# Contiguous stationary operands in the Walsh-Hadamard steps, with the gather of a step split between ScalarE and VectorE

**Trace summary.** The page is one execution under the profiler, slowest core; times in us unless marked ns, Lnnn a source line. Parts: engine busy times, 40 slices in busy tenths (PEclk is TensorE's granted clock), DMA queues, the critical chain, the costliest instruction groups (busy, mean ns, idle before and its releaser), DMA issues.

```text
span 914.8 us, 19510 instructions; the slowest of 8 cores (901.6 to 914.8 us)
## 1 busy us (share of the span) xinstructions
PE 781.9 (85%) x8340; PEld 650.1 (71%) x8340; DVE 507.9 (56%) x694; ACT 574.4 (63%) x691; POOL 298.1 (33%) x196
## 2 busy tenths in 40 slices
PE   2877975418969998999999999877997999999996
PEld 0335454314329988999999996227996999999995
DVE  0211311003874756777777775773773777777775
ACT  0211213203759937888888884567965888888882
POOL 0000000000000004767677772000002776767674
PEclk9999997667998999999999999997998999999999
DMA  8999989773956750465555657955670354545555
GB/s 254 322 327 320 287 239 325 233 219 89 328 165 277 328 178 3 162 184 186 182 176 174 183 171 221 331 200 229 265 287 2 117 177 153 177 152 172 160 163 160
DMA packets 60724, 189.41 MB, mean 207 GB/s; under 512 B 10848, under 2 KB 13536, under 8 KB 55520
## 3 DMA queue, kind: packets, MB, share of 16 engines
q1 hardware_dynamic: 56448, 170.32, 57.0%
q10 hardware_dynamic: 4192, 17.86, 6.4%
HBM read 119.47 MB, written 68.68 MB: 206 GB/s over the span
## 4 chain that ended last, share of the span: by engine, by line
PE 71%; DMA 18%; ACT 4%; DVE 4%; issue 3%; SPq 1%; ACTq 0%; DVEq 0%
PE psum L689 14%; PE psum L714 13%; PE psum L705 12%; PE psum L674 10%; DMA image<-x_modes 7%; PE psum L696 7%; PE psum L218 4%; DMA xin<-x_conv 4%; PE psum L625 3%; DMA mixed_modes<-rows 3%; DMA soft<-x_conv 2%; PE psum L635 2%; PE psum L249 2%; ACT image L726 2%; PE psum L610 2%
## 5 line engine op out<-in xcount | busy, mean ns | idle before, releaser
L816 POOL TENSOR_TENSOR soft<-soft,sign 128x1024 f32<-128x1024 f32 x64 | 137.3, 2146 | 601.8 <-ACT soft L794 601.8
L517 POOL TENSOR_TENSOR freq<-soft 128x512 f32<-128x512 f32 x128 | 160.5, 1274 | 5.0
L714 PE MATMUL psum<-wht_full,along_h 128*128 128x128 f32 x1024 | 131.6, 282 | 6.6 <-DVE along_h L924 6.6
L689 PEld LDWEIGHTS psum<-wht_full,gathered 128*128 128x128 f32 x992 | 128.4, 199 | 5.1 <-issue 0.2
L714 PEld LDWEIGHTS psum<-wht_full,along_h 128*128 128x128 f32 x1024 | 125.6, 196 | 8.4 <-issue 8.4
L689 PE MATMUL psum<-wht_full,gathered 128*128 128x128 f32 x992 | 128.3, 283 | 0.0
L674 PE MATMUL psum<-mix,image 128*128 128x128 f32 x1024 | 120.5, 282 | 6.4 <-ACT image L726 5.1
L705 PE MATMUL psum<-wht_full,freq 128*128 128x128 f32 x1024 | 125.0, 275 | 0.0
L674 PEld LDWEIGHTS psum<-mix,image 128*128 128x128 f32 x1024 | 119.7, 199 | 7.1 <-issue 5.2
L705 PEld LDWEIGHTS psum<-wht_full,freq 128*128 128x128 f32 x1024 | 119.4, 192 | 0.3
L891 DVE TENSOR_TENSOR soft<-psum,thr 128x1024 f32<-128x1024 f32 x64 | 78.3, 1224 | 70.3 <-ACT psum L786 70.3
(11 more groups left out here) (67 smaller groups left out, 817.7 us busy)
## 6 DMA issues: line engine op xcount, KB each, us to landing
image<-x_modes SPq DMA_DIRECT2D x16, 2048.0 KB, 22.8
resid<-normed SPq DMA_DIRECT2D x126, 256.0 KB, 3.9
y<-resid SPq DMA_DIRECT2D x63, 512.0 KB, 2.8
normed<-image SPq DMA_DIRECT2D x12, 2048.0 KB, 7.0
xin<-x_conv SPq DMA_DIRECT2D x40, 512.0 KB, 8.8
image<-mode_w ACTq DMA_DIRECT2D x8, 2048.0 KB, 32.1
gathered<-x_conv SPq DMA_DIRECT2D x8, 512.0 KB, 9.2
sign<-x_conv SPq DMA_DIRECT2D x8, 512.0 KB, 8.9
```

The source lines that it names most:

```text
L517: engine.tensor_tensor(freq[:, i % 2, s], part[:, :, 0], part[:, :, 1], op).then_inc(freq_made, 1)
L689: mm = pe.matmul(psum[:, bank + o, at:at + P], rows_of, k["wht_full"][:, :], start=True, stop=True)
L714: mm = pe.matmul(psum[:, bank + o, W * r + P * s:W * r + P * s + P], along_h[:, s, o, r::2], k["wht_full"][:, :], start=True, stop=True)
L816: pool.tensor_tensor(part, part, sign[:, i % 2, :], ALU.mult).then_inc(soft_made, 1)
```

**Old kernel.**

| what | before |
|---|---|
| median of 3 runs | 910.59 us (909.34 to 910.72) |
| profiled execution, span of the slowest core | 914.8 us (cores 901.6 to 914.8) |
| PE busy | 781.9 us (85%) |
| ScalarE (ACT) busy | 574.4 us (63%) |
| VectorE (DVE) busy | 507.9 us (56%) |
| GpSimd (POOL) busy | 298.1 us (33%) |
| DMA | 60724 packets, 189.41 MB, mean 207 GB/s |
| `resid` loads | 126 of 256 KB, median 3.9 us to landing |
| `y` stores | 63 of 512 KB, median 2.8 us to landing |

**Reference program.**

```python
# x: (16, 64, 256, 256), the output of layer 0
# (gelu of spectral + 1x1 convolution + x, then group normalisation)
f = fwht(fwht(x, axis=-1), axis=-2)            # Walsh-Hadamard along W, then along H
Wq = quaternion_weight(w_r, w_i, w_j, w_k)     # 64 x 64
f = jnp.einsum('oc,bchw->bohw', Wq, f)
f = jnp.sign(f) * jnp.maximum(jnp.abs(f) - T, 0.0)
y = ifwht(ifwht(f, axis=-1), axis=-2)
return y + x
```

**Patch.** All operands that TensorE loads as weights in a step now lie contiguous. The mix matmuls write each block of 128 columns with a distance of four elements in PSUM, so that the image holds runs of four rows per channel. Two engines, ScalarE for the first channel of a step and VectorE for the second, copy such runs into `gathered`, which has the rows innermost. The first step of an image is gathered too. In `inv_w` the rows of a result are taken as 0 to 127 and 128 to 255 and not as even and odd ones. So a partition of `resid` holds rows p and p + 128, and the transfers of `normed` and `y` in the steps move single rows of 1 KB where they moved pairs of 2 KB.

```diff
-    normed_r = normed_dram.rearrange("b f (s o) (p r) w -> b s f p o (r w)", p=HALF, o=2)
-    y_r = y_out.rearrange("b (s o) (p r) w -> b s p o (r w)", p=P, o=2)
+    normed_r = normed_dram.rearrange("b f (s o) p w -> b s f p o w", o=2)
+    y_r = y_out.rearrange("b (s o) (r p) w -> b s p (o r) w", p=P, o=2)
...
-        mixed = image[:, :].rearrange("p (r m o) -> p m o r", m=4, o=C)
+        mixed = image[:, :].rearrange("p (u t f o r) -> p t f o u r", u=ROW_UNITS, t=2, f=2, o=C)
...
-        gathered = sb("gathered", [P, 2 * 2, P, 2])
+        gathered = sb("gathered", [P, 2, 2, 2, P])
...
+        def piece_of(step, o):
+
+            return (gathered[:, o].rearrange("p t f (u r) -> p (t f) u r", r=ROWS),
+                    mixed[:, :, :, 2 * step + o].rearrange("p t f u r -> p (t f) u r"))
...
                         for f in range(2):
-                            sp.dma_start(layer_input(b, s)[HALF * f:HALF * f + HALF].rearrange("p (o q) -> p o q", o=2),
+                            sp.dma_start(layer_input(b, s).rearrange("p (o f w) -> p f o w", o=2, f=2)[:, f],
                                          normed_r[b, s, f]).then_inc(r_in[s % 2], 16)
...
                         for q in range(8):
                             at = UNIT * i + P * q
-                            mm = pe.matmul(psum[:, bank + q // 4, P * (q % 4):P * (q % 4) + P],
-                                           image[:, at:at + P], k["mix"][:, :], start=True, stop=True)
+                            put = psum[:, bank + q % 2, :].rearrange("p (m r) -> p r m", r=ROWS)[:, q // 2]
+                            mm = pe.matmul(put, image[:, at:at + P], k["mix"][:, :], start=True, stop=True)
                     elif kind == "fwd_w":
 
-                        if i == 0:
-
-                            for q in range(ROW_UNITS - SLOTS, ROW_UNITS):
-                                pe.wait_ge(*in_sbuf(b, "mix", q))
-                        else:
-                            pe.wait_ge(step_gathered, b * (STEPS - 1) + i)
                         for o in range(2):
+
+                            pe.wait_ge(step_gathered[o], b * STEPS + i + 1)
                             for f in range(2):
                                 for t in range(2):
                                     at = W * f + P * t
-                                    rows_of = mixed[:, 2 * t + f, o, :] if i == 0 else gathered[:, 2 * t + f, :, o]
-                                    mm = pe.matmul(psum[:, bank + o, at:at + P], rows_of, k["wht_full"][:, :],
-                                                   start=True, stop=True)
+                                    mm = pe.matmul(psum[:, bank + o, at:at + P], gathered[:, o, t, f],
+                                                   k["wht_full"][:, :], start=True, stop=True)
...
                                     mm = pe.matmul(psum[:, bank + o, W * r + P * s:W * r + P * s + P],
-                                                   along_h[:, s, o, r::2], k["wht_full"][:, :],
+                                                   along_h[:, s, o, P * r:P * r + P], k["wht_full"][:, :],
                                                    start=True, stop=True)
...
+            def gather_first(step):
+
+                put, got = piece_of(step, 0)
+                act.activation(put, got, ACT.Copy).then_inc(step_gathered[0], 1)
...
-                        got = slot_cols(slot).rearrange("p (r t m) -> p t r m", t=2, m=P)
-                        put = image[:, UNIT * i:UNIT * i + UNIT].rearrange("p (r t m) -> p t r m", t=2, m=P)
+                        got = slot_cols(slot).rearrange("p (t q) -> p t q", t=2)
+                        put = image[:, UNIT * i:UNIT * i + UNIT].rearrange("p (t q) -> p t q", t=2)
                         act.activation(put[:, 0], got[:, 0], ACT.Copy).then_inc(half_copied, 1)
...
+                for q in range(ROW_UNITS - SLOTS, ROW_UNITS):
+
+                    act.wait_ge(*in_sbuf(b, "mix", q))
+                gather_first(0)
...
-                    if step < STEPS:
-                        if step + 1 < STEPS:
-                            pairs = mixed[:, :, 2 * step + 2:2 * step + 4, :].rearrange("p m o r -> p m r o")
-                            act.activation(gathered[:, :, :, :], pairs, ACT.Copy).then_inc(step_gathered, 1)
+                    if step + 1 < STEPS:
+                        gather_first(step + 1)
...
+            def gather_second(step):
+
+                put, got = piece_of(step, 1)
+                dve.tensor_copy(put, got).then_inc(step_gathered[1], 1)
...
                         dve.tensor_tensor(along_w[:, 1, :], psum_of("fwd_w"), along_w[:, 0, :].bitcast(FP32),
                                           ALU.subtract).then_inc(copied[slot], 1)
+                        if step + 1 < STEPS:
+                            gather_second(step + 1)
```

More of the change, by code:

```diff
@@ L442, in images @@
             t.rearrange("p (f q) -> p f q", f=2)
-            for t in (gathered.rearrange("p m r o -> p (m r o)"), sign.rearrange("p s q -> p (s q)").bitcast(FP32),
+            for t in (gathered.rearrange("p o t f r -> p (o t f r)"), sign.rearrange("p s q -> p (s q)").bitcast(FP32),
                       soft[:, 0].rearrange("p o f w -> p (o f w)"))]
@@ L462, in images @@
         along_w_high = sem("along_w_high")
-        step_gathered = sem("step_gathered")
+        step_gathered = [sem(f"step_gathered{o}") for o in range(2)]
         abs_made, relu_made = sem("abs_made"), sem("relu_made")
@@ L579, in _ @@
                     if s >= 1:
-                        result = layer_input(b, s - 1).rearrange("p (o q) -> p o q", o=2)
+                        result = layer_input(b, s - 1).rearrange("p (n w) -> p n w", w=W)
                         begin = 0
                         if is_last(b, s - 1):
-                            begin = 1
+                            begin = 2
                             sp.wait_ge(first_result, 1)
@@ L877, in _ @@
                         dve.wait_ge(half_copied, b * ROW_UNITS + i + 1)
-                        got = slot_cols(slot).rearrange("p (r t m) -> p t r m", t=2, m=P)
-                        put = image[:, UNIT * i:UNIT * i + UNIT].rearrange("p (r t m) -> p t r m", t=2, m=P)
+                        got = slot_cols(slot).rearrange("p (t q) -> p t q", t=2)
+                        put = image[:, UNIT * i:UNIT * i + UNIT].rearrange("p (t q) -> p t q", t=2)
                         dve.tensor_tensor(put[:, 1], put[:, 0], got[:, 1], ALU.subtract)
                         dve.tensor_tensor(put[:, 0], put[:, 0], got[:, 1], ALU.add).then_inc(copied[slot], 1)
+                for q in range(ROW_UNITS - SLOTS, ROW_UNITS):
+                    dve.wait_ge(*in_sbuf(b, "mix", q))
+                gather_second(0)
                 for step in range(STEPS + 3):
```

**Effect.** Faster: a run takes 0.96% less time than it did.

The changed kernel takes 903.21 us (901.46 to 904.22, 6 runs), beside 911.87 us (909.34 to 1005.08, 6 runs) for the kernel before on the same chip. The ratio is 0.9904 with a 95% interval of 0.9886 to 0.9922, so the gain is 8.7 us (by the interval, some 7.1 to 10.4).

The account below looks back on a forecast made before the run. It took TensorE to bound the steps. About 11 us from some 60 steps plus about 1.2 us twice from the first steps summed to 13 us; it forecast 898.5 us, range 894 to 906.

Parts of the forecast that it names:

- The main cause: Steps, fwd_w and inv_w: contiguous stationary operands take 2 x 0.09 = 0.18 us off a step, about 11 us in all.
- The rival, the split gather: Steps, named with the experiments: the gain comes from relieving ScalarE and reordering its work, the stride costs nothing; no chance given.
- Transfers in rows of 1 KB: Step transfers: twice as many packets, perhaps 60 ns each, a share of some 70%, and loads still arrive.
- Its way to slower: Step transfers: 1 KB packets also cost 101 ns, share 114%, step about 7.4 us, kernel about 965 us; slower had chance 0.10.
- The mix: Mix matmuls: writing PSUM with 16 bytes between elements was expected to cost nothing.
- The step that failed: First step of each image: 3.85 - 1.8 = 2.0 us back, less a gather of 0.6 to 0.7; about 1.2 us twice.
- 60 saturated steps: Middle of the images: TensorE is saturated in some 60 of the 64 steps, each 0.18 us shorter, so about 11 us.

Follow-up runs that it names:

- the maximum: Changed kernel with VectorE gathering the second channel by a maximum of the piece with itself, not a copy; 948.71 us against 952.07 for the kernel before.

**Why the prediction was right, and where its sum was off.**

**The main cause, as predicted.** The gain comes from the layout of the stationary operands of fwd_w and inv_w, two of the four groups of matmuls in a step. The prediction said that TensorE is saturated in the steps and that sixteen matmul records take 1.88 us with a stationary operand of every second element and 1.79 us with a contiguous one. The runs show it, on cores and in stretches with a granted clock of 1.00: with inv_w alone strided again, inv_w took 1.89 us and a step 6.37; with fwd_w alone strided, fwd_w took 1.88 and a step 6.37; with both strided a step took 6.47 us as before the change, and with neither 6.29. Whole spans agree: on the cores of one chip with a mean clock of 0.93 or more, the kernel with both strided took 902.7 and 901.9 us, the kernel before 900.4 and 901.8, and those with one strided 897.6 and 896.4. The stride of the stationary operands is the cause of the gain. The periods from one fwd_h to the next, 31 in each image, gave 5.4 + 4.8 = 10.2 us, where the prediction had put about 11 for 60 saturated steps.

**The rival, the split gather.** The other thing that the change does in a step is to share the gather of the channels between ScalarE and VectorE. With both gathers put on ScalarE the step stayed at 6.29 us, and with the split kept but the strides put back it was 6.47. Relief of ScalarE was worth nothing in a step: before the change the chain of waits held TensorE alone in the middle of an image.

**Transfers in rows of 1 KB, as predicted but for the size.** The prediction estimated 60 ns for a packet of 1 KB against 101 ns at 2 KB and a DMA share of some 70%. A packet took 51 ns and the share stayed at 57.2%. Its way to slower, a packet of 1 KB that costs 101 ns too and a step of 7.4 us, did not come about.

**The mix, as predicted.** A distance of 16 bytes between the elements that a matmul writes to PSUM cost nothing: a unit of the mix took 1.79 us before and after, and the whole mix of the first image 60.0 and 60.1 us. ScalarE's timeline in the mix of the changed kernel (core 6), waiting for TensorE at each unit:

```profile
325.39 0.60 ACT L779 ACTIVATE image<-psum 128x512 f32<-128x512 f32 x1 [1.19 <-PE psum L680]
327.18 0.60 ACT L779 ACTIVATE image<-psum 128x512 f32<-128x512 f32 x1 [1.19 <-PE psum L680]
```

The Trainium skill ("PSUM — Partial Sum Buffer", Specifications) says that any non-contiguous access there slows matmuls significantly. The mix of this kernel shows no such cost, and the measurement decides.

**The step that failed: what the first fwd_w of an image gives back.** In the kernel before, the stationary elements of this group lay 1 KB apart and it took 3.85 us. The prediction took the distance for the reason, put the contiguous group at 1.8 us, counted 2.0 us back for each image, and 2.4 us in all after the added gathers. The reason was right and the size was not. In the kernel before, the granted clock stayed at 1.00 under the group in 4 of 16 cases (8 cores, 2 images), and it took 3.75 us in each of them. In the others the clock fell under it, and it took 3.75 to 3.86 us. On the timeline of core 7, then by stretches of core 7 and core 0 (us, busy time of TensorE, weight loads, VectorE, ScalarE and GpSimd, granted clock, DMA share, GB/s):

```profile
326.52 3.75 PE L689 MATMUL psum<-wht_full,image 128*128 128x128 f32 x16 [2.10 <-DVE image L881]
```

```profile
326.52:330.27 3.75, 3.75 (x24) 3.63 (x30) 0.00 (x0) 0.00 (x0) 0.00 (x0) 1.00 0.02 5
...
338.00:341.85 3.85, 3.85 (x24) 3.63 (x28) 0.00 (x0) 0.00 (x0) 0.00 (x0) 0.59 0.02 4
```

So it was the distance and not the clock. In the changed kernel the contiguous group took 2.02 us in the 3 of 16 cases in which the clock stayed at 1.00. With both groups put back to every second element, and the first step still gathered, it took 2.12 us in all six cases at 1.00. But in the other 13 cases of the changed kernel the clock was at 0.50, the level of 1.2 GHz, for a part of the group or all of it, and it took 2.69 to 3.76 us. Cores 6, 0 and 3, each from the start to the end of its group:

```profile
333.56:335.58 2.02, 2.02 (x24) 1.90 (x28) 0.00 (x0) 0.00 (x0) 0.00 (x0) 1.00 0.03 8
...
329.50:332.68 3.18, 3.18 (x24) 2.96 (x30) 0.00 (x0) 0.00 (x0) 0.00 (x0) 0.60 0.02 5
...
667.56:671.32 3.76, 3.75 (x16) 3.46 (x16) 0.00 (x0) 0.00 (x0) 0.00 (x0) 0.50 0.00 0
```

Ahead of the group TensorE now stands idle for 2.84 us, waiting for the gathers, where it was 2.10 us. Core 0:

```profile
329.50 3.18 PE L689 MATMUL psum<-wht_full,gathered 128*128 128x128 f32 x16 [2.84 <-ACT gathered L742]
```

The mean of the group over the 16 cases went from 3.81 to 2.99 us. That gives 0.8 us and not 2.0, and the added gather takes 0.74 of it, near the 0.6 to 0.7 that the prediction had allowed. Some 0.1 us is left for each image. The whole stretch from the first mix matmul to the first fwd_h gave 0.0 and 0.4 us. So the term that was mis-sized is the contiguous group at 1.8 us, which the lower clock made 2.99 us long. Whether the longer wait ahead of it has a part in the fall of the clock, no run shows: it fell under the group in 12 of 16 cases before.

**What the step periods lack.** 62 periods shorter by 0.18 us would give 11.2 us. The first two of each image are not bound by TensorE and kept their length (5.7 and 6.8 us in the first image, on most cores, before and after). In the second image the third period took 6.94 us or a little more on seven of the eight cores, against 6.46 to 6.51 before. With both gathers on ScalarE it was 6.27 to 6.28 us on the four cores with a clock of 1.00. So VectorE's part of the split cost 0.66 us there. In that period of core 0 of the changed kernel (VectorE's gather is the COPY of L831):

```profile
691.42 2.14 POOL L823 TENSOR_TENSOR soft<-soft,sign 128x1024 f32<-128x1024 f32 x1 [2.25 <-PE psum L705]
691.57 2.27 DVE L831 COPY gathered<-image 128x512 f32<-128x512 f32 x1
...
692.80 2.25 PE L689 MATMUL psum<-wht_full,gathered 128*128 128x128 f32 x16
...
693.89 0.97 PEld L689 LDWEIGHTS psum<-wht_full,gathered 128*128 128x128 f32 x8 [0.23 <-DVE gathered L831]
```

The copy that takes 0.42 us elsewhere started 0.15 us after a GpSimd product and ended 0.28 us after it, and the second half of fwd_w waited for it.

All told the prediction had a sum of 13 us (its 898.5 us is 12 below the 910.59 us of the kernel before), and the measurement is 8.7 us (by the interval, 7.1 to 10.4). The first fwd_w groups account for about 2 us of the difference and the periods for about 1, which leaves 10 us. The rest lies in stretches for which the prediction counted nothing, above all at the end: from the start of the last inv_w group to the end of the span it took 6.4 us and not 5.6, as the clock fell under that group on five cores of the changed kernel's profiled execution (3.52 to 3.65 us, where 2.02 at a clock of 1.00) and on one core of the other. Stretches in which nothing was changed moved by up to 3.7 us between the two profiled executions, so nothing finer can be said of it.

**What to carry to other kernels.**

Where TensorE is saturated with small matmuls whose data is the stationary operand, compare groups that differ only in the layout of that operand. Here 5% for each of two groups in a step was nearly the whole gain, and it could be read off the kernel before. Where a long group has both a bad access pattern and a low clock, look through the other cores and images for a case of it at full clock: here four of sixteen had one, and they put the 3.75 us down to the pattern. Then price the group that will replace it at the clock which that place is granted, and not at the best one: 2.99 us on average here and not 2.02. When work is moved to VectorE beside a busy GpSimd, count what GpSimd loses, and ask first whether the engine that was relieved had set the pace at all.

**What the runs showed of the hardware.**

**The price of the stride vanishes below full clock.** With both operands strided, core 0 ran at a granted clock of 0.81 between 420 and 430 us. There all three kinds of group took the same 2.13 us:

```profile
420.34 2.13 PE psum L705 x16
422.47 1.05 PE psum L696 x4
423.52 2.13 PE psum L689 x16
425.66 2.13 PE psum L714 x16
```

The contiguous groups of the kernel with both gathers on ScalarE also took 2.13 us at 0.81 (core 0, the same 10 us). At 0.50 the first fwd_w of an image took 3.76 us contiguous and 3.75 us with every second element, and that is also what it took with elements 1 KB apart at a clock of 1.00. A whole step at 0.81 took 7.45 us with both, one or none of the operands strided. So the change gains in a step only where the clock is full, and a step at one of these lower clocks shows none of it. The Trainium skill ("SBUF — State Buffer", Door 1: The DMA port swizzle) describes lines of 16 bytes in which at least two hits give full bandwidth. By that rule every second fp32 element, two in each line, would be free. These traces show 5% for it at full clock. Elements 1 KB apart, one in a line, took 3.75 us against 2.02 us, which agrees with the rule.

**VectorE's gather and GpSimd's product slow each other.** The product of 128x1024 elements takes 2.14 us when VectorE gathers nothing, 2.30 us beside the copy of 0.42 us, and 2.57 us beside the maximum of 0.68 us (medians of 64). Whichever started second was held up. In the changed kernel the copy started first in 464 of 480 overlapping pairs and took 0.42 us, and the product 2.30 us. In the 16 pairs in which the product started first it took 2.14 us, and the copy 2.27 us. The Trainium skill ("SBUF — State Buffer", Who interferes with whom) states that VectorE's copies in a 2-port mode, and its instructions with two SBUF inputs, contend with GpSimd through the shared port pair, and that the one issued first keeps it. The traces agree with both parts: the copy that started 0.15 us after a product took 2.27 us, and the maximum, which has two SBUF inputs, lengthened the product by 0.43 us.
